# Layer 1 as one stream over four token chunks, with attention on causal tiles and the other products as pairs of 64 rows

### What is the reference?

```python
x = x + L1_attn(layernorm(x), Wq, Wk, Wv, Wo)       # 16 heads, 16 features, values of 64
x = x + L1_ffn(layernorm(x), w_gate, w_up, w_down)  # hidden 3072, integer weights / 127
# L1_attn
q, k, v = heads(h @ Wq), heads(h @ Wk), heads(h @ Wv)
qf, kf = taylor_exp(q), taylor_exp(k)   # [1, x / 2, vec(x x^T) / (4 sqrt(2))]
A = tril(qf @ kf.T)                     # with s = q.k/4:  A = 1 + s + s*s/2
y = (A @ v) / (qf * cumsum(kf)).sum()
out = y @ Wo
# L1_ffn
h = silu(x @ wg.T) * (x @ wu.T)
out = h @ wd.T
```

### What was edited?

Layer 0's FFN also writes its result to DRAM (x1). During layer 0's attention the layer 1 weights are converted to bf16 by 25 transfers from DRAM to DRAM. Layer 1 is one block: four chunks of 512 tokens, in each 8 blocks of two heads, in each block 4*tc+4 key tiles of 128. Scores, a square on ScalarE, a mask on VectorE for the diagonal tiles only, and products with the values; the 0.5 of all earlier tiles comes through a sum of V kept by GpSimd (the factor 1/2 cancels against the denominator). Between the halves of a step come quotas of "fills": norms (ST1, ST3), Q, K, V of the next chunk, O, gate/up and down (GU, DN) of the previous one. In the stream each fill runs as pairs of products on 64 rows each, into two PSUM banks, with rows swapped between passes; before and after the stream fills run on 128 rows. Weights stream through a ring of four slabs.

The diff, cut to its core:

```diff
+            def convert(m):
+                nm, j = CONV[m]
+                e.dma_start(dram["s" + nm][j], dram["f" + nm][j]).then_inc(d_wc, 16)
 
...
+                if n % 5 == 4:
+                    convert(n // 5)
...
+                        e.wait_ge(f_add, NG2 * tch + dcc * NCOL + col + 1)
+                        e.dma_start(dram["x1"][tc][:, dcc * 512:(dcc + 1) * 512], xs(dcc, tc)
+                                    ).then_inc(d_x1[tc], 16)
...
+    add(PRE, "ST1", 0)
+    add(PRE, "Q", 0)
+    add(PRE, "K", 0)
+    add(PRE, "ST1", 1)
+    add(PRE, "V", 0, 4)
+    add(WIN[0], "Q", 1)
+    add(WIN[0], "K", 1)
+    add(WIN[0], "V", 1, 4)
+    add(WIN[0], "ST1", 2)
+    add(WIN[1], "Q", 2)
+    add(WIN[1], "K", 2)
+    add(WIN[1], "V", 2, 2)
+    add(WIN[1], "O", 0, 4)
+    add(WIN[1], "V", 2, 1, 2)
+    add(WIN[1], "ST3", 0)
+    add(WIN[1], "V", 2, 1, 3)
+    add(WIN[1], "GU", 0, 24)
+    add(WIN[1], "ST1", 3)
+    add(WIN[1], "DN", 0, 4)
...
+    add(WIN[3], "DN", 1, 1, 1)
+    add(WIN[3], "O", 2, 4)
+    add(WIN[3], "DN", 1, 1, 2)
+    add(WIN[3], "ST3", 2)
+    add(WIN[3], "DN", 1, 1, 3)
+    add(WIN[3], "GU", 2, 24)
+    add(WIN[3], "DN", 2, 1)
+    add(POST, "DN", 2, 1, 1)
+    add(POST, "O", 3, 4)
+    add(POST, "DN", 2, 1, 2)
+    add(POST, "ST3", 3)
+    add(POST, "DN", 2, 1, 3)
+    add(POST, "GU", 3, 24)
+    add(POST, "DN", 3, 4)
...
+    def passes(n):
+        return [12, 12, 12, 12] if FILLS[n][0] == "DN" else [8, 8]
+
...
+    STEPS = [(tc, r, kt) for tc in range(NT) for r in range(8) for kt in range(4 * tc + 4)]
+    NST = len(STEPS)
+    FIRST = [i for i in range(NST) if STEPS[i][2] == 0]
+    LASTS = [i for i in range(NST) if STEPS[i][2] == 4 * STEPS[i][0] + 3]
+    BLOCK = [8 * tc + r for tc, r, _ in STEPS]
+    DIAG = [kt - 4 * tc for tc, r, kt in STEPS]
...
+            def fill_slots(n):
+                ready(n)
+                pa = FB[n % 2][:, 0:512]
+                pb = FB[n % 2][:, 512:1024]
+                ln = passes(n)
+                nk = 2 * sum(ln) // 4
+                for p in range(len(ln)):
+                    if p > 0:
+                        e.wait_ge(b_pass, PASS0[n] + p)
+                    k0 = (p // 2) * ln[0]
+                    ra = slice(0, 64) if p % 2 == 0 else slice(64, 128)
+                    rb = slice(64, 128) if p % 2 == 0 else slice(0, 64)
+                    for k in range(k0, k0 + ln[0]):
+                        wa, xa = operands(n, k, 0)
+                        wb, xb = operands(n, k, 1)
+                        first = p == 0 and k == 0
+                        last = p == len(ln) - 1 and k == nk - 1
+                        e.matmul(pa, wa[ra], xa[ra], start=first, stop=last)
+                        m = e.matmul(pb, wb[rb], xb[rb], start=first, stop=last)
+                        if k == k0 + ln[0] - 1:
+                            m.then_inc(b_pass, 1)
+                        yield
+
...
+            def scores(i):
+                tc, r, kt = STEPS[i]
+                if i >= 1:
+                    e.wait_ge(b_sq, i)
+                if kt == 0:
+                    e.wait_ge(b_qm, BLOCK[i] + 1)
+                    if r == 0:
+                        e.wait_ge(b_act, ACT_OUT[WHERE[("K", tc, 0)] + 1])
+                c0 = 128 * max(DIAG[i], 0)
+                k0 = (r // 4) * T + kt * 128
+                q = QM[BLOCK[i] % 2]
+                e.matmul(SS1[:, 0:512 - c0], K1[0:64, k0:k0 + 128], q[0:64, c0:512],
+                         start=True, stop=True)
+                e.matmul(SS1[:, 512:1024 - c0], K1[64:128, k0:k0 + 128], q[64:128, c0:512],
+                         start=True, stop=True).then_inc(b_s, 1)
+
...
+            def values(i, half):
+                tc, r, kt = STEPS[i]
+                c0 = 128 * max(DIAG[i], 0)
+                a = AT[i % NA]
+
+                ra, rb = (0, 64) if half == 0 else (64, 0)
...
+                e.matmul(GY1[0:65, c0:512], v_half(V1, kt * VW, r, ra),
+                         a[ra:ra + 64, 0:512 - c0], start=start, stop=(DIAG[i] >= 0 and half == 1),
+                         skip_group_check=True)
+                m = e.matmul(GY1[0:65, 512 + c0:1024], v_half(V1, kt * VW, 8 + r, rb),
+                             a[rb:rb + 64, 512:1024 - c0], start=start,
+                             stop=(DIAG[i] >= 0 and half == 1), skip_group_check=True)
+                m.then_inc(b_x if half == 0 else b_y, 1)
+
...
+            rest = fill_stream()
+            scores(0)
+            for i in range(NST):
+                if i + 1 < NST:
+                    scores(i + 1)
+                for _ in range(QUOTA[i][0]):
+                    next(rest)
+                values(i, 0)
+                for _ in range(QUOTA[i][1]):
+                    next(rest)
+                values(i, 1)
+            for _ in rest:
+                pass
+            for n in POST:
+                fill_dense(n)
+
...
+            def square(i):
+                e.wait_ge(b_s, i + 1)
+                if i >= NA:
+                    e.wait_ge(b_y, i - NA + 1)
+                w = 512 - 128 * max(DIAG[i], 0)
+                e.activation(AT[i % NA].rearrange("p (h t) -> p h t", h=2)[:, :, 0:w],
+                             SS1.rearrange("p (h t) -> p h t", h=2)[:, :, 0:w],
+                             AF.Square, scale=0.25, bias=CB[:, 1:2]).then_inc(b_sq, 1)
+
+            def out_a(b):
+                e.wait_ge(b_y, LASTS[b] + 1)
+                if b >= 2:
+                    e.wait_ge(b_nrm, b - 1)
+                    e.wait_ge(d_den1, 16 * (b - 1))
+                e.activation(TU1[b % 2][0:65, 0:512], GY1[0:65, 0:512], AF.Copy).then_inc(b_ga, 1)
+
...
+            def mask(i):
+                w = 512 - 128 * DIAG[i]
+                e.wait_ge(b_sq, i + 1)
+                v = AT[i % NA].rearrange("p (h t) -> p h t", h=2)[:, :, 0:w]
+                e.scalar_tensor_tensor(v, v, 1.0,
+                                       TRILX[:, 0:w].unsqueeze(1).broadcast_to([128, 2, w]),
+                                       AL.add, AL.mult).then_inc(b_msk, 1)
+
+            def out_b(b):
+                e.wait_ge(b_y, LASTS[b] + 1)
+                if b >= 2:
+                    e.wait_ge(d_den1, 16 * (b - 1))
+                e.tensor_copy(TU1[b % 2][0:65, 512:1024], GY1[0:65, 512:1024]).then_inc(b_gb, 1)
+
+            def reciprocals(b):
+                e.wait_ge(d_dt1, 16 * (b + 1))
+                e.reciprocal(DT1[:, :], DT1[:, :]).then_inc(b_rec, 1)
+
+            def normalize(b):
+                tc, r = divmod(b, 8)
+                e.wait_ge(d_rb1, 16 * (b + 1))
+                e.wait_ge(b_ga, b + 1)
+                if r == 0 and tc > 0:
+                    e.wait_ge(b_pass, done(WHERE[("O", tc - 1, 3)]))
+                tu = TU1[b % 2]
+                e.tensor_mul(Y1[0:64, r * 512:(r + 1) * 512], tu[0:64, 0:512], RB1[0:64, 0:512])
+                e.tensor_mul(Y1[64:128, r * 512:(r + 1) * 512], tu[0:64, 512:1024],
+                             RB1[0:64, 512:1024]).then_inc(b_nrm, 1)
+
+            def settle(b):
+                reciprocals(b)
+                normalize(b)
+
...
+                if i == FIRST[b] + 3 and b > 0:
+                    settle(b - 1)
...
+            def den_out(b):
+                e.wait_ge(b_ga, b + 1)
+                e.wait_ge(b_gb, b + 1)
+                e.dma_start(dram["den1"][b:b + 1], TU1[b % 2][64:65, :]).then_inc(d_den1, 16)
+                e.wait_ge(d_den1, 16 * (b + 1))
+                if b > 0:
+                    e.wait_ge(b_rec, b)
+                    e.wait_ge(d_rc1, 16 * b)
+                e.dma_start(DT1[:, :], dram["den1"][b].rearrange("(p f) -> p f", f=8)
+                            ).then_inc(d_dt1, 16)
+
+            def den_in(b):
+                e.wait_ge(b_rec, b + 1)
+                e.dma_start(dram["rden1"][b].rearrange("(p f) -> p f", f=8), DT1[:, :]
+                            ).then_inc(d_rc1, 16)
+                e.wait_ge(d_rc1, 16 * (b + 1))
+                if b > 0:
+                    e.wait_ge(b_nrm, b)
+                e.dma_start(RB1[0:64, :], dram["rden1"][b].partition_broadcast(64)
+                            ).then_inc(d_rb1, 16)
+
```

More of the change, by code:

```diff
@@ L34, in _pair_major, with _slabs @@
     return np.ascontiguousarray(t.reshape(8, 128, 1024))
[L37 to L40, removed]
+def _slabs(a, ncols):
+    return np.ascontiguousarray(np.stack(
+        [_tile_km(a[:, j:j + ncols]) for j in range(0, a.shape[1], ncols)]))
 def host_prepare(inputs):
@@ L61, in host_prepare @@
     H["b2"] = np.ascontiguousarray(np.asarray(inputs["L0_ffn_b2"], f32).reshape(8, 128).T)
[L62 to L68, removed]
+    first = [8 * (r // 4) + r % 4 for r in range(8)]
+    hp = first + [h + 4 for h in first]
+    vcols = (np.asarray(hp)[:, None] * 64 + np.arange(64)[None, :]).ravel()
+    yrows = (np.asarray([h + 4 * s for h in first for s in range(2)])[:, None] * 64
+             + np.arange(64)[None, :]).ravel()
```

(220 more changed lines are left out.)

639 lines of the change are left out of this document (319 added, 320 removed).

### What does the profiler show before the change?

One profiled execution on the slowest core, in us unless ns is written; L12 is line 12 of the kernel. 1 busy time (PEld: TensorE's weight loads), 2 busy tenths in 40 slices (PEclk: granted clock), 3 DMA queues, 4 the chain that ended last, 5 costly groups with the idle time before them and its releaser, 6 DMA issues. The chain is left out here.

```text
span 2935.8 us, 35309 instructions; the slowest of 8 cores (2905.1 to 2935.8 us)
## 1 busy us (share of the span) xinstructions
PE 2337.9 (80%) x11156; PEld 1001.6 (34%) x11156; DVE 1114.3 (38%) x2056; ACT 1223.2 (42%) x1734; POOL 166.4 (6%) x271
## 2 busy tenths in 40 slices
PE   4888887878883769999985976666666849999996
PEld 1222222222221324444432633334333314444442
DVE  3444445445553330000022255555555343413420
ACT  1467655667782133113122145565555431111110
POOL 1010111111111000000000000000000000010000
PEclk8899988889887889999997965555555879999998
DMA  8133434534346032332212010000000045575527
GB/s 101 51 105 98 133 101 140 123 105 125 113 142 211 10 72 86 72 72 72 54 33 43 1 30 1 1 1 1 1 1 1 1 63 74 87 83 61 87 22 157
DMA packets 209425, 200.90 MB, mean 68 GB/s; under 512 B 130592, under 2 KB 177696, under 8 KB 208736
## 3 DMA queue, kind: packets, MB, share of 16 engines
q0 software_dynamic: 107328, 139.48, 23.4%
q1 hardware_dynamic: 101920, 59.16, 7.9%
HBM read 228.76 MB, written 25.43 MB: 87 GB/s over the span
## 5 line engine op out<-in xcount | busy, mean ns | idle before, releaser
L642 ACT ACTIVATE P<-S,NEGC 128x1024 bf16<-128x1024 f32 x512 | 551.4, 1122 | 234.7 <-PE S L510 208.3
L527 PE MATMUL G<-P,V 128*128 128x512 bf16 x1024 | 334.5, 411 | 5.8 <-DVE TU L682 4.8
L510 PE MATMUL S<-QP,KP 64*128 64x512 bf16 x1024 | 214.7, 414 | 35.4 <-ACT P L642 27.0
L1032 PE MATMUL PH<-XLNA,W1S 128*128 128x512 bf16 x1024 | 223.5, 382 | 15.2 <-DMA W1S<-w1b 14.1
L1046 PE MATMUL PH<-HSB,W2S 128*128 128x512 bf16 x1024 | 221.3, 379 | 2.1 <-ACT HSB L1057 2.1
L1495 PE MATMUL PGU<-XLN,WGS 128*128 128x512 bf16 x768 | 183.1, 382 | 26.4 <-DMA WUS<-wu 26.4
L1280 PE MATMUL PZB<-Z,ONES_B 1*64 1x256 bf16 x128 | 49.6, 387 | 174.8 <-DVE Y L1419 174.8
L1076 DVE TENSOR_TENSOR X<-X,TF 128x512 f32<-128x512 f32 x32 | 22.1, 692 | 434.1 <-ACT TF L1066 434.1
L1501 PE MATMUL PGU<-XLN,WUS 128*128 128x512 bf16 x768 | 182.7, 381 | 0.0
L1528 ACT ACTIVATE SGT<-PGU 128x512 bf16<-128x512 f32 x96 | 57.3, 597 | 269.7 <-PE PGU L1495 269.7
L1515 PE MATMUL PDN<-HH,WDS 128*128 128x512 bf16 x768 | 166.2, 379 | 2.9 <-DVE HH L1548 2.3
(11 more groups left out here) (208 smaller groups left out, 3263.3 us busy)
## 6 DMA issues: line engine op xcount, KB each, us to landing
WSL<-w POOLq DMA_DIRECT2D x128, 512.0 KB, 4.7
W1S<-w1b SPq DMA_DIRECT2D x16, 1024.0 KB, 5.2
W2S<-w2b SPq DMA_DIRECT2D x16, 1024.0 KB, 6.6
WGS<-wg POOLq DMA_DIRECT2D x12, 1024.0 KB, 9.6
WUS<-wu POOLq DMA_DIRECT2D x12, 1024.0 KB, 13.9
WDS<-wd POOLq DMA_DIRECT2D x16, 768.0 KB, 8.2
RB<-rden SPq DMA_DIRECT2D x64, 128.0 KB, 4.3
w1b<-WTB POOLq DMA_DIRECT2D x32, 256.0 KB, 4.0
```

The costliest lines, as they stand in the source:

```text
L510: m = e.matmul(S[:, (i % 2) * 1024 + aa * 512: (i % 2) * 1024 + aa * 512 + 512], KP[pr % 2][64 * aa:64 * aa + 64, kt * 128:(kt + 1) * 128] ...
L527: m = e.matmul(G[b % 2][:, aa * 512:(aa + 1) * 512], V0[:, v0:v0 + 128], P[i % 4][:, aa * 512:(aa + 1) * 512], start=(kt == 0), stop=(kt = ...
L642: e.activation(P[i % 4][:, :], S[:, (i % 2) * 1024:(i % 2) * 1024 + 1024], AF.Exp, bias=NEGC[pr % 2][:, 0:1]).then_inc(s_exp, 1)
L1032: i = e.matmul(PH1[:, (g % 4) * 512:(g % 4) * 512 + 512], W1S[fb % 2][:, c * 512 + fi * 128: c * 512 + fi * 128 + 128], XLN[:, x0: x0 + 51 ...
```

### What were the times without the change?

| | us |
|---|---|
| time, median of 3 runs | 2945.87 (2934.61 to 2947.33) |
| profiled execution, span of the slowest core | 2935.8 |
| spans of the eight cores | 2905.1 to 2935.8 |
| TensorE products busy | 2337.9 (80%) |
| ScalarE busy | 1223.2 (42%) |
| VectorE busy | 1114.3 (38%) |

### What happened to the run time?

The kernel now needs 2.8% less time.

The changed kernel took 2871.37 us (median of 5 runs), the kernel before 2943.69 us; the ratio is 0.9722, 95% interval 0.9683 to 0.9761, so 2.8% faster where 2600 us was forecast. Ratios here leave out executions in which a whole die ran at a lower clock (two of the changed kernel's five; the other three took 2847.94 to 2871.37 us), so a ratio and its two medians can differ slightly.

What follows compares the result with a forecast made beforehand. TensorE's products were taken to bound layer 1's stream: 1520 + 60 + 95 + 721 + 188 = 2584 us, plus some 15 for conversions and time over the span. Predicted 2600 us, 2510 to 2740; faster 0.92.

Steps and rivals of the forecast that it cites:

- a stream that TensorE bounds: Layer 1, chunks 1 to 3: products of the previous chunk fill the attention's gaps; 2837 slots, 721 us with norms.
- the sum: Chunks 1 to 3: 2837 slots x 0.216 us = 613 us, 696 us at 0.88, with 25 us for five norms.
- The conversions beside layer 0's attention … add some 15: Layer 0: weight conversions during its attention, together with the time over the span, add some 15 us.
- Which VectorE waits out: Layer 1, chunk 0: denominators go through four transfers, one 4.3 us, VectorE waiting; 12 us for each of eight blocks, 95 us.
- Pairs: Layer 1's stream: two 64-row products run together, counted as one slot; a dense product costs 0.216 us at full clock.
- Clock: Chunks 1 to 3: granted clock 0.88, as in layer 0's attention, making 613 us of slots 696 us.
- Start and tail: Layer 1: start (input reload, norm, first projections) 60 us; tail 800 dense slots, 173 us, and 15 us of waits.
- The strongest way to the slower side: Stream: half-pass waits and squares keep clock at 0.50, slot 0.43 us, kernel about 3100 us; slower overall given 0.06.

### Why was the prediction right in its direction and wrong in its size?

**What made the kernel faster: the filled gaps, 183 us.** Layer 1 went from 1418 to 1235 us. The prediction said that the old attention's 580 us at half clock would be replaced by a stream that TensorE bounds, and in the main that held: it was busy for 684 of the 838 us of chunks 1 to 3. It is the interleaving that does it: with all projections, norms and FFN products of a chunk done in one place, and the attention on causal tiles left alone, the same products took 1282 us in place of 976, and the kernel 3167 us, 7.8% more than before the change. Attention alone has a granted clock of 0.52 to 0.60 and in chunk 3 goes at 2.02 us a step, bound by the loop of score, square and handover; with fills in its gaps chunks 1 to 3 had 0.86 to 0.96.

**What took most of the forecast gain away: two waits for small transfers.** The prediction summed to 2584 us of span against 2846 measured, 262 us short. Of these 91 are in layer 0, 43 in chunk 0, 117 in chunks 1 to 3, and 11 in the start and the tail. The products themselves were priced about right: in chunks 1 to 3 TensorE was busy for 684 us where the sum had 696. But it stood idle for 154 us there, where the sum allowed 25 us. In layer 0 and in the stream alike VectorE waits in its order for a denominator's transfers, and what TensorE needs next stands behind that wait.

**"The conversions beside layer 0's attention … add some 15": this term was mis-sized.** It was meant to hold the time over the span as well, and measured 92 us in layer 0. The prediction gave no working for it; by bytes there was room (the DMA engines had been busy for 0.42 of the time there). What the conversions hit is latency: each block's denominators go through several small transfers that VectorE waits for in its order. That wait grew from 52 to 126 us, TensorE's wait for VectorE's copies behind it from 47 to 111 us, and the attention went from 790 to 869 us. With the conversions moved to layer 0's FFN the two waits were 59 and 48 us, the attention 797 us, and the kernel took 2778 us, 2.6% of the old time less than the change as it was made. The other 13 of the 92 us lie before and after the attention, and their cause stays open. The Trainium skill, "DMA: Bandwidth & Descriptors", section "Queues, rings and completion order", says that each DMA engine takes turns between the queues it has work for, a packet at a time. The traces agree in so far as transfers of one queue slowed those of another: VectorE's longest wait for a reciprocal was 13.4 us beside the conversions and 7.0 us without them; whether at the engines or at the memory no run here separates.

**"Which VectorE waits out" was applied to chunk 0 only: the step that failed.** The prediction saw that VectorE stands still while the reciprocals travel, priced it at 12 us a block in chunk 0 (measured 138 us for the chunk, 17 a block) and then left it out of chunks 1 to 3, where it allowed 25 us for norms and nothing for this. But the wait stands in every block, three steps after its start, with the masks of the diagonal tiles behind it. VectorE waited 212 us for the broadcast reciprocals in the stream, and TensorE 173.5 us for VectorE's masks and copies. The diagonal tiles are a block's last four, after 4, 8 or 12 others in chunks 1 to 3, so the damage fades: TensorE's waits for masks and copies were about 58, 87, 22 and 10 us in chunks 0 to 3, while VectorE's own wait was 39, 73, 52 and 48 us. Only moving the normalization later in VectorE's order, with no instruction added or removed, took the stream from 976 to 855 us and the kernel to 2743 us, 4.1% of the old time less. Chunk 0 then took 94 us, and chunks 1 to 3 took 761 us where 721 were forecast; 92 us of TensorE's idle time were left in these, and why stays open. With both moves the kernel took 2665 us, 6.6% of the old time or some 194 us less than the change as it was made: the two losses add, and together they are most of the 262 us.

**What held.** Pairs: two products on 64 rows start 0.03 us apart and a pair costs 0.215 us, as assumed. Clock: 0.88 was assumed for chunks 1 to 3, and 0.86, 0.94 and 0.96 granted. Start and tail were off by 6 and 5 us. The strongest way to the slower side, half clock through the stream, did not happen with the fills spread out; with the fills in one place it happened in the attention, and the kernel took 3167 us.

**The pairs' share.** Fills on 128 rows between attention on 64 rows cost about 0.1 us at each change of form and made the kernel some 42 us slower. The Trainium skill, "TensorEngine Tiling (Array Packing)", section "Key Properties", says that a change of tiling mode drains TensorE; the trace fits this, with 0.31 us from a pair to a product on 128 rows against 0.215 us between pairs. So the pairing is a small part of the gain and the interleaving the large one.

### What carries over to other kernels?

Before work is interleaved, list for each in-order engine what stands behind each of its waits: a wait of 6 us for a result that nobody needs yet cost a second engine 4.7 us, however idle the first engine was, because the second engine's input stood next in the order. Price background transfers by the small transfers on the path that they slow, not by the bandwidth left over, and put them beside a stage that asks for its data a block ahead. An attention whose loop goes through two engines wants other products in its gaps twice over: for the gaps and for the clock.

### What did the runs show of the hardware?

The granted clock followed how the products were spread: the same attention products ran at 0.54 in chunk 3 when they stood alone, TensorE busy for 187 of 246 us, and chunk 3 had 0.96 with fills between them, busy for 246 of 274 us. These are near TensorE's levels of 1.2 and 2.4 GHz. In the changed kernel a pair followed a pair after 0.215 us in a stretch granted 1.00, and after 0.43 us in one granted 0.50, right behind a product with the values that had waited 5.81 us for VectorE's mask:

```profile
1948.61 0.50 PE L1502 MATMUL GY<-AT,V 64*65 64x384 bf16 x1 [5.81 <-DVE AT L1690]
...
1950.05 0.63 PE L1434 MATMUL FB<-XL,WR 64*128 64x512 bf16 x1
...
1950.48 0.63 PE L1434 MATMUL FB<-XL,WR 64*128 64x512 bf16 x1
```

Removing idle time therefore paid more than the idle time itself: the later normalization took 101 us of TensorE's idle time out of the stream and shortened it by 121 us, as the same products were busy for 728 us in place of 748.

DMA engines busy 0.70 of the time cost layer 0's FFN 13 us of 448, while 0.55 in place of 0.43 went with 72 us on an attention of 797: the share of busy time did not tell the damage. The attention goes through a chain of small transfers in each block, and the FFN loads a block ahead; these two stages are all that the runs show of this.
